# Put-off sums, weight halving and q normalising on VectorE, and an end staged tile by tile: a cross-attention and feed-forward kernel on eight cores

## The chip, the cores and the metric

One Trainium2 chip; the kernel runs on all 8 cores, and core c takes batch c of 8. No core talks to another, the weights are repeated on each. The time is the device time of the slowest core in microseconds (us). Before the change it was 287.38 us, the median of 3 runs (286.49 to 287.89).

## The reference

```python
x = x + xattn(layernorm(x), ctx)        # x (8, 256, 256), ctx (8, 1601, 128)
x = x + ffn(layernorm(x))
# xattn: 16 heads of 128
q = rmsnorm(h @ Wq, gq); k = rmsnorm(ctx @ Wk, gk); v = ctx @ Wv   # per head
out = softmax(q k' / sqrt(128)) v;  out @ Wo
# ffn: inner width 1024
bitlinear(x, w, b) = act_quant(rms_norm(x)) @ weight_quant(w).T + b  # 8-bit rows, ternary weights
h = gelu(silu(bitlinear(x, w1, b1))); h = layer_norm(h) * g + b
out = bitlinear(h, w2, b2)
```

## The kernel before, in words

A core holds x as two tiles of 128 rows, and its context as 13 tiles of 128 rows (NT; the last has 65). The 16 heads go in four groups g of four heads (512 columns) and in 8 units u of two heads (2 x 256 queries, so again 512 columns). A unit takes 13 steps, 104 in all, numbered n.

Float32 products are made from bfloat16 halves: an operand's upper half is its own upper 16 bits or a copy, its lower half ("_lo") is made by a subtraction, and a product is three matmuls (hi hi, hi lo, lo hi; `product`, L1061 to L1063).

A step n does on TensorE (PE): the scores of tile n+3 (`scores`), the jobs listed in `AT[n]`, then the sum of softmax weights times context of tile n (`weighted`). On ScalarE (ACT): two exponentials of 256 columns into p_f (L534). On VectorE (DVE): the lower half of p_f (`p_lower`, L672) and, ahead of the jobs, its addition into acc (`add_up`, L824), from which the softmax's sums come. VectorE and ScalarE take the jobs of `AT[n-3]` in their step n.

The jobs: "k" projects a context tile for a group of heads, only to get the norms of k (ScalarE squares each head with a sum, L478, or copies one square for VectorE to reduce, L471 and L750, for the six tiles in `BY_VECTOR`); "q" projects x; "turn" transposes a unit's q and ScalarE and VectorE split it (`turn_upper`; `turn_lower`, L792); "wk" takes it through Wk' to qp, split by `qp_upper` and `qp_lower`; "wvo" makes Wv Wo; "den" and "out" finish a unit (`take_out`, L847). Jobs of the loop share three PSUM banks in turn, so the third job after one waits until that one's bank was read. The list `BEFORE` runs ahead of the loop (the opening). Square roots are chains of about ten small VectorE instructions, in the loop woven in two per step from a generator called `fill` (`q_scales`, `k_scales`).

GpSimd (POOL) makes the lower halves of the weights (L390, L394, L399), two lower halves of the context (L413), multiplies q by its norms (L409, all units but the first), and adds the last bias to x_res (L420), which it may start when the first layer's 8-bit rows of that tile are written. SyncE (SP) issues nearly all loads; ScalarE issues the two of g_rows at its start.

The end (feed-forward) handles two tiles t: hidden values (L915), tanh and silu (L577, L922), gelu with sums (L583), variance (L589), centring and scaling (L935, L948), its maximum (L950), rounding to 8 bits, one half of the columns by VectorE (L882, L883) and one by ScalarE (L600, L602), transposes (L1244), the down product (L1255) and the output (L971).

## Time and profile before

| what | value |
|---|---|
| median of the runs | 287.38 us |
| the profiled execution | 285.82 us |
| its span on the slowest core (core 4) | 283.9 us |
| spans of the cores | 279.8 to 283.9 us |
| granted TensorE clock, mean of core 4 | 0.937 |
| DMA, mean over the span | 48 GB/s |

The span runs from the first to the last instruction of a core; 1.9 us of the profiled execution lie around it. Engines: PE is TensorE's matmuls, PEld its weight loads, DVE VectorE, ACT ScalarE, POOL GpSimd, SP SyncE. A line such as L824 is that line of the kernel before; a helper's line (L672 is `lower`, L450 is `copy`) serves many operations, and the tile names tell them apart. A busy matmul of 512 columns is listed with some 0.38 us, but in a stretch without waits the next begins 0.216 us behind it.

### The profile page before, as it was taken

The page shows a single profiled execution, that of the slowest core. Times are in us where ns is not written, and L with a number is a line of the kernel's source. Part 1 is how long each engine was busy: PE and PEld are TensorE (multiplying, and loading weights), DVE is VectorE, ACT ScalarE, POOL GpSimd, SP SyncE. Part 2 cuts the span into 40 slices and gives each one's busy share as a digit, 9 for nine tenths or more (in the row PEclk, how much of TensorE's full clock was granted, in tenths as well). Part 3 has the DMA queues.
Part 4 walks back from the last instruction along what each step waited for, and adds up shares of the span by engine and source line. Part 5 has one row for each costly group of instructions (what it writes and reads, how often), then busy time and mean ns, then how long its engine had stood idle before and what let it go on. Part 6 is the DMA issues. An engine that isn't in the chain of part 4 may idle for free.

```text
span 283.9 us, 4213 instructions; the slowest of 8 cores (279.8 to 283.9 us)
## 1 busy us (share of the span) xinstructions
PE 239.7 (84%) x1155; PEld 116.0 (41%) x1177; DVE 230.5 (81%) x501; ACT 214.0 (75%) x738; POOL 34.8 (12%) x36
## 2 busy tenths in 40 slices
PE   8287895999889799999799999999999999845025
PEld 2123341444445344544354445456555445411013
DVE  0548999958769964778879888899998989899794
ACT  1149777799976799899967877789899995517553
POOL 2040454300305100002040000030000000020000
PEclk9669997999999999999999999999999999998655
DMA  3889980000000000000000000750000000000001
GB/s 67 214 222 306 327 280 2 0 3 0 0 1 3 0 0 1 2 0 0 5 0 0 0 2 1 235 211 0 0 2 1 0 3 0 0 0 0 0 1 37
DMA packets 5892, 13.69 MB, mean 48 GB/s; under 512 B 429, under 2 KB 2926, under 8 KB 5358
## 3 DMA queue, kind: packets, MB, share of 16 engines
q1 hardware_dynamic: 5582, 13.31, 15.2%
q10 hardware_dynamic: 288, 0.13, 0.3%
q8 instruction: 9, 0.15, 0.2%
q14 instruction: 13, 0.11, 0.1%
HBM read 13.17 MB, written 0.26 MB: 47 GB/s over the span
## 4 chain that ended last, share of the span: by engine, by line
PE 59%; DVE 20%; ACT 8%; issue 5%; DMA 5%; POOL 1%; DVEq 0%; SPq 0%; ACTq 0%; POOLq 0%
PE bank L1063 16%; PE bank L1061 16%; PE bank L1062 15%; DMA wq_all<-in_Wq 5%; DVE acc L824 4%; ACT squares_out L478 3%; PE bank L1215 3%; DVE p_lo L672 3%; ACT p_f L534 2%; PE bank L1141 2%; PE bank L1104 1%; PE bank L1255 1%; PE bank L1101 1%; DVE qT_lo L792 1%; DVE x_res L847 1%
## 5 line engine op out<-in xcount | busy, mean ns | idle before, releaser
L534 ACT ACTIVATE p_f<-bank,guard,rk 128x256 f32<-128x256 f32 (+1 forms) x208 | 107.9, 590 | 25.3 <-PE bank L1063 20.4
L672 DVE TENSOR_TENSOR p_lo<-p_f 128x512 bf16<-128x512 f32 (+1 forms) x92 | 67.8, 738 | 23.2 <-ACT p_f L534 22.7
L824 DVE TENSOR_TENSOR acc<-acc,p_f 128x512 f32<-128x512 f32 (+1 forms) x88 | 66.9, 760 | 1.5 <-ACT p_f L534 0.6
L478 ACT ACTIVATE squares_out<-bank 128x128 bf16<-128x128 f32 x216 | 57.9, 325 | 2.6 <-PE bank L1063 2.5
L478 ACT ACTIVATION_READ_ACCUMULATOR squares_out<-bank 128x1 f32 x216 | 51.2, 259 | 0.0
L1063 PE MATMUL bank<-qp_hi,cT_lo 128*128 128x512 bf16 (+1 forms) x104 | 39.3, 378 | 0.2
L1062 PE MATMUL bank<-qp_lo,cT_hi 128*128 128x512 bf16 (+1 forms) x100 | 38.0, 380 | 0.4
L1061 PE MATMUL bank<-qp_hi,cT_hi 128*128 128x512 bf16 (+1 forms) x97 | 36.9, 380 | 0.9 <-DVE qp_lo L672 0.8
L1063 PE MATMUL bank<-p_f,c_lo 128*128 128x512 bf16 (+1 forms) x91 | 35.5, 390 | 0.1
L1061 PE MATMUL bank<-p_f,c_hi 128*128 128x512 bf16 (+1 forms) x88 | 34.4, 391 | 0.6 <-ACT o_f L450 0.5
L1062 PE MATMUL bank<-p_lo,c_hi 128*128 128x512 bf16 (+1 forms) x91 | 34.6, 380 | 0.3
L1061 PE MATMUL bank<-wk_f,cT_hi 128*128 128x512 bf16 x50 | 19.6, 393 | 7.8 <-DVE qT_lo L792 6.4
L409 POOL TENSOR_TENSOR qf<-qf,rq 128x512 f32<-128x512 f32 x7 | 9.8, 1410 | 95.6 <-DVEq L767 95.6
L1062 PE MATMUL bank<-wk_lo,cT_hi 128*128 128x512 bf16 x52 | 19.9, 382 | 0.9 <-ACT squares_out L478 0.8
L1063 PE MATMUL bank<-wk_f,cT_lo 128*128 128x512 bf16 x51 | 20.0, 392 | 0.0
L1062 PEld LDWEIGHTS bank<-qp_lo,cT_hi 128*128 128x128 bf16 (+1 forms) x104 | 10.1, 97 | 15.6 <-issue 3.9
L1061 PEld LDWEIGHTS bank<-qp_hi,cT_hi 128*128 128x128 bf16 (+1 forms) x104 | 10.2, 98 | 15.1 <-issue 2.9
L1063 PEld LDWEIGHTS bank<-qp_hi,cT_lo 128*128 128x128 bf16 (+1 forms) x104 | 10.2, 98 | 12.5 <-issue 0.3
L847 DVE SCALAR_TENSOR_TENSOR x_res<-bank,rec,x_res 128x256 f32<-128x256 f32 x32 | 13.9, 475 | 1.0 <-PE bank L1063 0.8
L1063 PEld LDWEIGHTS bank<-p_f,c_lo 128*128 128x128 bf16 (+1 forms) x92 | 8.8, 96 | 12.1 <-issue 0.3
L1061 PEld LDWEIGHTS bank<-p_f,c_hi 128*128 128x128 bf16 (+1 forms) x92 | 9.0, 97 | 9.8 <-ACT o_f L450 1.4
L1062 PEld LDWEIGHTS bank<-p_lo,c_hi 128*128 128x128 bf16 (+1 forms) x92 | 9.0, 98 | 9.1 <-issue 0.6
(185 smaller groups left out, 369.9 us busy)
## 6 DMA issues: line engine op xcount, KB each, us to landing
wq_all<-in_Wq SPq DMA_DIRECT2D x4, 512.0 KB, 15.9
wo_f<-in_Wo SPq DMA_DIRECT2D x1, 2048.0 KB, 16.9
wk_f<-in_Wk SPq DMA_DIRECT2D x4, 256.0 KB, 11.9
wvT<-in_WvT SPq DMA_DIRECT2D x1, 1024.0 KB, 13.2
wq_all<-in_w1T SPq DMA_DIRECT2D x1, 1024.0 KB, 7.4
wq_all<-in_w2T SPq DMA_DIRECT2D x1, 1024.0 KB, 10.2
ctx_f<-in_ctx SPq DMA_DIRECT2D x1, 768.0 KB
wkT_f<-in_WkT SPq DMA_DIRECT2D x1, 768.0 KB, 10.1
```

The costliest lines, as they stand in the source:

```text
L409: pool.tensor_tensor(q4, q4, r4, ALU.mult).then_inc(q_normed, 1)
L478: ins = act.activation(squares_out[:, n % 2, h], src[:, h], ACT.Square, accum_out=sums[:, j:j + 1])
L534: e = act.activation(p_f[0:rows, t, q], bank[0:rows, s, q], ACT.Exp, scale=rk[0:rows, g, at + j:at + j + 1], bias=guard[0:rows, 1:2])
L672: dve.tensor_tensor(dst, src, hi, ALU.subtract).then_inc(made, 1)
L792: dve.scalar_tensor_tensor(out=qT_lo[:, i % 2, :], in0=bank[:, bank_at(j), :], scalar=g_col[:, 0:1], in1=qT_hi[:, i % 2, :], op0=ALU.mult, ...
L824: dve.tensor_tensor(acc[0:rows, u % 2, :], a, p_f[0:rows, t, :], ALU.add).then_inc(added, 1)
L847: ins = dve.scalar_tensor_tensor(out=x_res[:, c % QT, :], in0=bank[:, bank_at(i), j * DIM:(j + 1) * DIM], scalar=rec[:, u % 2, c:c + 1], i ...
L1061: pe.matmul(dst, a_hi, b_hi, start=start, stop=False)
L1062: pe.matmul(dst, a_hi, b_lo, start=False, stop=False)
L1063: return pe.matmul(dst, a_lo, b_hi, start=False, stop=stop)
L1141: last = pe.matmul(dst[:, a * DIM:(a + 1) * DIM], wvT[:, h * C:(h + 1) * C], wo_f[:, h, :], start=True, stop=True)
L1215: last = pe.matmul(dst, ctx_f[0:rows, t, :], p_f[0:rows, t, :], start=start, stop=stop)
```

## The change

- VectorE's additions into acc come behind the jobs of a step, not ahead of them; those of steps 1 to 12 of the first unit are put off and made two per step in steps 7 to 12. `fill` runs three pieces per step, not two.
- The lower halves of groups 1 to 3 of Wq and WkT and of groups 2 and 3 of Wk, and the normalising of q for units 2 to 7, go from GpSimd to VectorE, at set steps; the context's second lower half too (tiles 6 to 12, in step 5; the cut was at 5).
- Opening: the fifth k tile comes ahead of the first turn, the k norms' chain is cut in two around the first qp, the idle matmuls are set anew, ScalarE squares tiles 10 and 12 itself, the loads of g_rows wait for x.
- End: the last unit's sum is copied and split in two halves of 256 columns; silu of tile 0 comes ahead of the hidden values of tile 1; gelu of tile 0 ahead of tanh of tile 1; the last bias waits for the first tile's variance; ScalarE rounds all of tile 0, and VectorE 5/8 of tile 1.

```diff
-    IDLE_WORK = {("q", 0, 0): 2, ("turn", 0, 0): 2, ("scores", 0, 0): 3}
+    IDLE_WORK = {("q", 0, 0): 2, ("turn", 0, 0): 3, ("scores", 0, 0): 1}
+    C_CUT = 6
+    ADD_FROM = 7
...
-    BEFORE = [("x", 0, 0), ("x", 1, 0), ("q", 0, 0), ("q", 1, 0)] + [("k", t, g) for t, g in k_all[:4]]
-    BEFORE += [("turn", 0, 0)] + [("k", t, g) for t, g in k_all[4:6]] + [("wk", 0, 0)] + [("k", t, g) for t, g in k_all[6:early_k]]
+    BEFORE = [("x", 0, 0), ("x", 1, 0), ("q", 0, 0), ("q", 1, 0)] + [("k", t, g) for t, g in k_all[:5]]
+    BEFORE += [("turn", 0, 0)] + [("k", t, g) for t, g in k_all[5:6]] + [("wk", 0, 0)] + [("k", t, g) for t, g in k_all[6:early_k]]
...
+    WK_LO_AT = [None, None] + [min(n - 2 for n in AT if any(j[0] == "k" and j[2] == g for j in AT[n])) for g in range(2, G4)]
...
-    BY_VECTOR = [j for j in SQUARES if j in [("k", t, 0) for t in (1, 4, 6, 8, 10, 12)]]
+    BY_VECTOR = [j for j in SQUARES if j in [("k", t, 0) for t in (1, 4, 6, 8)]]
...
+        Q_CUT = (0, 5)
...
# GpSimd
-                pool.wait_ge(f_q1_made[t], 1)
+                pool.wait_ge(f_varied[0], 1)
...
-            split_ctx(0, 0, K_PART)
             pool.wait_ge(rk_made, 1)
             normalise_q(1)
-            split_ctx(1, K_PART, NT)
+            split_ctx(0, 0, C_CUT)
             wk_lower(1)
-            pool.wait_ge(qT_lo_made, 2)
-            wq_lower(1)
-            wkT_lower(1)
-            wk_lower(2)
-            for g in range(1, G4):
-                normalise_q(2 * g)
-                normalise_q(2 * g + 1)
...
# ScalarE
-                copy(o_f[:, u % 2, :], bank[:, BANK_O, :]).then_inc(o_copied, 1)
+                for q in (slice(0, SQ), slice(SQ, W)) if u == LAST else (slice(0, W),):
+                    copy(o_f[:, u % 2, q], bank[:, BANK_O, q]).then_inc(o_copied, 1)
...
+            act.wait_ge(ld["x"], 16)
             act.dma_start(g_rows[:, 0, :], gq.partition_broadcast(P)).then_inc(ld["g"], 16)
...
-            for t in range(QT):
-                for c in range(FH):
-                    tanh(t, c)
-            for t in range(QT):
-                gelu(t)
-                variance(t)
+            for c in range(FH):
+                tanh(0, c)
+            gelu(0)
+            for c in range(FH):
+                tanh(1, c)
+            variance(0)
+            gelu(1)
+            variance(1)
             y_squares(0)
             quantise_right(0)
+            q2_turned(0)
             y_squares(1)
-            q2_turned(0)
             quantise_right(1)
             q2_turned(1)
...
# VectorE: new normalised(i), wk_lower(g), wq_lower(g), wkT_lower(g), each one tensor_tensor as on GpSimd
-                elif JOBS[i] == ("k", K_PART - 1, 0):
-                    whole(k_scales(0, K_PART, 0))
+                elif JOBS[i] == ("turn", 0, 0):
+                    early = k_scales(0, K_PART, 0)
+                    for _ in range(6):
+                        next(early)
                 elif JOBS[i] == ("wk", 0, 0):
+                    whole(early)
                     cT_lower(2)
-                    c_upper(0, K_PART)
-            c_upper(K_PART, NT)
+                    c_upper(0, C_CUT)
...
+            def adds_at(n):
+                if n < ADD_FROM or n >= STEPS:
+                    return []
+                if n < 2 * ADD_FROM - 1:
+                    return [(0, w) for w in (2 * (n - ADD_FROM) + 1, 2 * (n - ADD_FROM) + 2)]
+                return [(n // NT, n % NT)] if n % NT else []
...
                     p_lower(u, t)
-                    if t:
-                        add_up(u, t)
-                    if t == NT - 1:
-                        acc_lower(u)
+                for g in range(1, G4):
+                    B = 2 * g * NT
+                    if n == (4 if g == 1 else B - 10):
+                        wkT_lower(g)
+                    if n == (4 if g == 1 else B - 22):
+                        wq_lower(g)
+                    if g > 1 and n == WK_LO_AT[g]:
+                        wk_lower(g)
+                if n == 5:
+                    c_upper(C_CUT, NT)
+                    dve.wait_ge(c_hi_made, 2)
+                    lower(c_lo[:, C_CUT:NT, :], ctx_f[:, C_CUT:NT, :], c_hi[:, C_CUT:NT, :], c_split)
...
-                        fill = chain(fill, q_scales(g))
+                        fill = chain(fill, q_scales(g), normalised(2 * g), normalised(2 * g + 1))
                     i += 1
-                for _ in range(2):
+                for v, w in adds_at(n):
+                    add_up(v, w)
+                    if w == NT - 1:
+                        acc_lower(v)
+                for _ in range(3):
                     next(fill, None)
...
-            for t in range(QT):
-                for c in range(FH):
-                    ffn_silu(t, c)
-            whole(ffn_mean(0))
+                if t == 0:
+                    for c in range(FH):
+                        ffn_silu(0, c)
+            mean = ffn_mean(0)
+            next(mean)
+            ffn_silu(1, 0)
+            whole(mean)
+            ffn_silu(1, 1)
...
# TensorE: weighted() waits for the context's second half at tile C_CUT; the last unit's output products wait for their own half of o
```

## Rows read from the trace of the kernel before

**Rows 1.** The page: busy time of each engine, its share, its instructions.
```profile
PE 239.7 (84%) x1155; PEld 116.0 (41%) x1177; DVE 230.5 (81%) x501; ACT 214.0 (75%) x738; POOL 34.8 (12%) x36
```

**Rows 2.** Windows: stretch, length, busy us of PE, PEld, DVE, ACT, POOL, clock, DMA.
```profile
60.00:75.00 15.00, 14.94 (x69) 6.95 (x68) 11.80 (x24) 14.37 (x74) 2.88 (x2) 1.00 0.01 2
75.00:97.00 22.00, 18.55 (x102) 9.62 (x102) 18.23 (x35) 16.92 (x70) 4.95 (x3) 1.00 0.01 1
97.00:120.00 23.00, 22.82 (x118) 10.96 (x119) 15.82 (x28) 21.24 (x97) 0.00 (x0) 1.00 0.00 1
...
132.00:155.00 23.00, 21.14 (x112) 10.96 (x113) 20.37 (x38) 18.92 (x80) 6.11 (x4) 1.00 0.01 1
```

**Rows 3.** Timeline of the opening: start, length, engine, line, tiles; wait in brackets.
```profile
29.96 0.69 DVE L672 TENSOR_TENSOR qp_lo<-bank,qp_hi 128x512 bf16<-128x512 f32 x1
...
31.09 0.82 DVE L672 TENSOR_TENSOR cT_lo<-wT,cT_hi 128x640 bf16<-128x640 f32 x1
...
32.01 0.39 PE L1061 MATMUL bank<-wk_f,cT_hi 128*128 128x512 bf16 x1 [0.48 <-issue]
...
35.21 2.58 POOL L413 TENSOR_TENSOR c_lo<-ctx_f,c_hi 128x1024 bf16<-128x1024 f32 x1
...
36.31 2.02 DVE L672 TENSOR_TENSOR p_lo<-p_f 128x512 bf16<-128x512 f32 x1
```

**Rows 4.** Timeline of steps 5 to 7 of the first unit, where PE stands.
```profile
44.57 1.02 ACT L534 ACTIVATE p_f<-bank,guard,rk 128x256 f32<-128x256 f32 x2 [3.65 <-DVEq L775]
...
46.63 0.61 PE L1061 MATMUL bank<-wk_f,cT_hi 128*128 128x512 bf16 x1 [3.44 <-DVE qT_lo L792]
```

**Rows 5.** Windows around that stand.
```profile
47.50:48.50 1.00, 1.00 (x4) 0.41 (x3) 1.00 (x1) 1.00 (x10) 1.00 (x1) 0.50 0.00 0
...
50.00:51.00 1.00, 1.00 (x6) 0.48 (x5) 1.00 (x2) 0.58 (x2) 1.00 (x2) 1.00 0.00 0
```

**Rows 6.** Groups by form: busy us, mean ns, idle before.
```profile
L824 DVE TENSOR_TENSOR acc<-acc,p_f 128x512 f32<-128x512 f32 x80 | 61.5, 768 | 1.5 <-ACT p_f L534 0.6
...
L784 DVE TENSOR_TENSOR qf<-qf,rq 128x512 f32<-128x512 f32 x1 | 0.7, 692 | 0.2 <-DVEq L767 0.2
...
L935 DVE SCALAR_TENSOR_TENSOR p_f<-p_f,f_nm,wk_f 128x1024 f32<-128x1024 f32 x2 | 2.6, 1282 | 0.2 <-DVE f_nm L931 0.2
```

**Rows 7.** Timeline: the stands of PE in the second, third and fifth unit.
```profile
77.83 0.38 PE L1062 MATMUL bank<-wk_lo,cT_hi 128*128 128x512 bf16 x1 [0.84 <-ACT squares_out L478]
...
79.09 0.68 DVE L824 TENSOR_TENSOR acc<-acc,p_f 128x512 f32<-128x512 f32 x1
...
80.49 0.40 PE L1061 MATMUL bank<-wk_f,cT_hi 128*128 128x512 bf16 x1 [0.75 <-DVE qT_lo L792]
...
92.62 1.52 DVE L824 TENSOR_TENSOR acc<-acc,p_f 128x512 f32<-128x512 f32 x1
...
94.86 0.40 PE L1061 MATMUL bank<-wk_f,cT_hi 128*128 128x512 bf16 x1 [1.47 <-DVE qT_lo L792]
...
141.48 0.40 PE L1061 MATMUL bank<-wk_f,cT_hi 128*128 128x512 bf16 x1 [0.75 <-DVE qT_lo L792]
```

**Rows 8.** Timeline of the last unit's end and the first layer.
```profile
246.89 0.28 PE L1061 MATMUL bank<-wvo_hi,o_f 128*128 128x256 bf16 x1 [0.76 <-DVE o_lo L672]
...
253.62 1.51 POOL L420 TENSOR_TENSOR x_res<-x_res,b_bc 128x256 f32<-128x256 f32 x2 [64.71 <-DVE f_q L883]
...
254.40 0.76 DVE L722 SCALAR_TENSOR_TENSOR f_h<-f_h 128x1 f32<-128x1 f32 x2
```

**Rows 9.** Timeline of the second layer, to the end.
```profile
269.69 0.81 ACT L600 ACTIVATE p_f<-p_f,round_up,f_f 128x512 f32<-128x512 f32 x1 [1.64 <-DVEq L953]
...
270.61 0.15 DVE L941 TENSOR_SCALAR f_nv<-f_var 128x1 f32<-128x1 f32 x1
...
281.17 0.48 DVE L971 SCALAR_TENSOR_TENSOR xln<-bank,f_s,x_res 128x256 f32<-128x256 f32 x1 [0.63 <-PE bank L1255]
```

**Rows 10.** DMA issues: KB, median us from issue to landing.
```profile
g_rows<-in_gk ACTq DMA_DIRECT2D x1, 64.0 KB, 8.7
```

More of the change, by code:

```diff
@@ L830, in o_lower @@
             def o_lower(u):
-                dve.wait_ge(o_copied, u + 1)
-                lower(o_lo[:, u % 2, :], o_f[:, u % 2, :], o_hi[:, u % 2, :], o_split)
+                for i, q in enumerate((slice(0, SQ), slice(SQ, W)) if u == LAST else (slice(0, W),)):
+                    dve.wait_ge(o_copied, u + 1 + i)
+                    lower(o_lo[:, u % 2, q], o_f[:, u % 2, q], o_hi[:, u % 2, q], o_split)
             def reciprocals(j, u):
@@ L953, in ffn_y @@
                 dve.sem_inc(f_scale_made[t], 1)
-                for ins in quantise(f_q2[:, t, 0:W], f_b[:, t, 0:W], f_a[:, t, 0:W], f_f2[:, col]):
-                    if ins is not None:
-                        ins.then_inc(f_q2_made[t], 1)
-                    yield
+                a = Q_CUT[t] * P
+                if a:
+                    for ins in quantise(f_q2[:, t, 0:a], f_b[:, t, 0:a], f_a[:, t, 0:a], f_f2[:, col]):
+                        if ins is not None:
+                            ins.then_inc(f_q2_made[t], 1)
+                        yield
             def ffn_scale2(t):
@@ L1155, in through_wvo @@
             def through_wvo(i, u, s):
[L1156 removed]
+                pe.wait_ge(o_split, u + 1 + (s if u == LAST else 0))
                 pe.wait_ge(wvo_lo_made, u + 1)
@@ L1208, in weighted @@
                     pe.wait_ge(o_copied, u)
-                if u == 0 and t in (0, K_PART):
+                if u == 0 and t in (0, C_CUT):
                     pe.wait_ge(c_split, 1 if t == 0 else 2)
```

39 lines of the change are left out of this document (27 added, 12 removed).

## The prediction, made before the changed kernel was run

> **What bounds the kernel now.** I read the page's busy times first [rows 1]: PE, DVE and ACT all stand between 75% and 84%, so no engine's total decides and the stages have to be read one by one. The windows [rows 2] do that. From 60 to 75 us PE is busy 14.94 of 15.00 and ACT 14.37: both are full. From 97 to 120 PE is full. In 75 to 97 PE has 3.45 us free and in 132 to 155 1.86, and in just these two GpSimd works (4.95 and 6.11 us). So in the loop PE sets the time, with ACT close behind until about 80 us, and only what PE waits for can be won. Then the timelines: where PE stands, and for whom. The largest stand is at 43 to 46.6: PE waits 3.44 us for the split of the second turn (qT_lo), and ACT has waited 3.65 us for the roots of the k norms, both on DVE [rows 4]. After it the granted clock is 0.50 (1.2 GHz), from 46.6 to about 49.9, and 1.00 (2.4 GHz) again from 50 us [rows 5]. The next are 0.75, 1.47 and 0.75 us, all on qT_lo [rows 7]. The end is a chain of DVE and ACT with PE mostly idle [rows 8, 9].
>
> **Why DVE is late.** A GpSimd instruction from 35.21 to 37.79 (2.58 us) lies across a p_lo begun at 36.31 that takes 2.02 us and ends at 38.33, 0.54 behind it [rows 3]. The 80 additions of full tiles take 768 ns in the mean where one without a neighbour takes 0.68 [rows 6, 7]; the one at 92.62 takes 1.52. An operation of DVE with two inputs in SBUF thus waits until GpSimd's is over. The Trainium skill says this in "SBUF — State Buffer", section "SBUF: two separate sides": the pair of ports is an exclusive lock, the first holds it for its whole instruction and the other fully blocks. By that rule, the trace agrees.
>
> **The change part by part.**
>
> *Work moved to DVE.* Six normalisings at 0.69 (the one that DVE does now [rows 6]) are 4.15; three halves of Wq, 128x1024, at 1.28 (L935, the nearest two-input row) 3.85; three of WkT and two of Wk at 0.69, 3.45; the context's 128x896 about 1.13 and its cast some 0.6 more than one cut would add, but the cast is there now too. Sum 12.6; two reductions fewer (0.67 each) leave 11.3 us. What goes: 4.95 + 6.11 + 2.88 us of GpSimd in the windows, plus some 8 before 60 us, of which DVE lost what it had ready. With 88 ns on 80 additions alone (7.0) and about as much on p_lo, o_lo and the rest, some 15 us. So DVE's total hardly moves, to -4 us; bounds: +11 if nothing of the blocking goes, -4. In 75 to 97, 97 to 120 and 132 to 155 DVE has 3.8, 7.2 and 2.6 us free [rows 2], so this work is hidden; without that cover each us would be a us.
>
> *Opening, to step 5.* DVE now does, behind the first turn's split at about 27.5: six of ten root pieces (0.21 each), qp_lo (to 29.7, now begun at 29.96 [rows 3]), four pieces (30.5), the last part of cT. Scores can begin 0.9 us earlier, but k tiles 8 and on need cT_lo, which took 0.82 at 31.09 and let PE on at 32.01 [rows 3]. The roots' end also frees GpSimd's first normalising, some 1.1 us, just before that cT_lo. If it slips in, cT_lo comes at 32.7 and ACT's squares of tile 8 start 0.7 later than now; if not, they start as now or earlier. From there ACT is the chain: tiles 8 and 9 (1.5 us; four squarings follow one another every 0.25), exponentials of step 1 (1.0), tiles 10 and 11 (2.0; one was a copy of 0.6 before), step 2 (1.0), tile 12 (1.0), step 3, the turn's copy (0.7), step 4: 9.2 us, to 42.6. DVE has its roots ready at 42.3 because six additions and the 2.58 us of GpSimd are out of the way, and the turn's split at 43.6. Step 5's exponentials start at 42.6 instead of 44.57, and PE meets the turn's bank at 43.6 instead of 46.63, with almost no stand, so the slow clock behind it goes: eight matmuls that took 0.42 each and not 0.216, 1.65 us [rows 4, 5]. For ACT that makes 2.9 us by step 9 and 3.5 to 4.1 when the small waits for a slow PE are gone. The better case is 5.0. I take 4.0. Between there and 75 us both PE and ACT are full [rows 2], so the 4.0 are carried, not added to.
>
> *Put-off sums.* In steps 7 to 12 DVE has p_lo, two additions, three pieces: at most 2.4 us a step, against 2.0 to 2.6 of PE and ACT. It falls back by about 1.7 us at step 12, where PE takes a p_lo some four us after it is made. Cost nothing; without that cover 1.7.
>
> *Additions behind the jobs, no GpSimd.* The turn's split at 79.69 comes 0.6 earlier, as the addition of 79.09 (0.68) stands ahead of it; the same at 141.48; the 1.47 at 94.86 is DVE's lateness by blocked instructions and goes [rows 7]. 0.6 + 0.6 + 1.4 and some 0.4 of small ones: 3.0. Bounds 1.2 and 3.5. What is next: PE waits for ACT's squares, 0.84 us before 77.83 [rows 7] and 0.74 at 138, which stay.
>
> *The loads of g_rows.* They start at 8.3 instead of 0.7 and took 8.7 us to land [rows 10]. DVE needs them at 18.4, and may have them 1.3 us later free of charge; they should land at 17 to 18. Bounds: 0.8 us won for x and Wq, 2 lost. I take 0.
>
> *End.* (a) Halves of o: a copy and a subtraction of 256 columns, 0.4 each, in place of 0.6 and 0.7: PE starts 0.5 before 246.89 [rows 8]. (b) The bias (1.51 us from 253.62) lies on the root of the first layer: two pieces take 0.76 where 0.25 is usual [rows 8]; away from there 0.85. (c) The same 1.51 us now start with the first variance, when DVE is at centring and then at the root of the second layer. Part of that root waits for gelu of tile 1 anyway; I price what is left at 0.4 (0 to 1.0), and the new order of silu and gelu wins 0.1 to 0.3. (d) Rounding tile 0 wholly on ScalarE: DVE starts tile 1's root at 269.75 instead of 270.61 [rows 9], 0.86. Tile 0 gets its transposes at 272.1 instead of 270.75 but its down product at 273.4 instead of 276.1, as its copies no longer stand behind tile 1's squares. So PE is free for tile 1's transposes by 276.5 (now 277.78), and the last output starts 1.55 before 281.17 [rows 9], (d)'s 0.86 in it. Sum 0.5 + 0.85 - 0.25 + 1.5 = 2.6; bounds 1.5 and 3.5.
>
> By the rule of the Trainium skill on the shared ports ("SBUF — State Buffer", section "SBUF: two separate sides"), (c) would be paid fully if GpSimd starts first, which speaks against moving the bias there.
>
> **The sum.** 4.0 + 3.0 + 0 + 2.6 = 9.6 us. The profiled execution would be 285.8 - 9.6 = 276.2; the median of the runs is 1.6 above it, so 277.8.
>
> **The rivals.**
> A. *The opening gives almost nothing* (about 0.5): GpSimd slips ahead of more than one DVE operation, or ACT, with two more full squarings (1.0 us) and nothing to spare until 80 us, stays the chain and PE's win is idle time. For it: ACT at 14.37 of 15. Against: the 3.65 us that ACT itself waited. Time: 277.8 + 3.5 = 281.3. 0.17.
> B. *All is won*: the better opening, 3.5 in the loop, 3.5 at the end, 0.5 by the loads: 12.5, so 274.9. 0.13.
> C. *The bias blocks the second root by the exclusive lock*: 1.0 to 1.5 in place of 0.4, everything else as forecast. It is the lock of [rows 3] on the chain of [rows 8]: 277.8 + 0.9 = 278.7. The page named above is its source as a rule. 0.15.
> D. *Slower: the loads of g_rows land late.* They queue behind the 512 KB of Wq and all that SyncE has issued by 8.3 us, and DVE's chain to the first roots stands behind them. Nothing is lost until 19.7 us, then us for us; with the loop and the end as forecast the gain is gone from 29.3 on, and at 32 us the time is 290. Against: 8.7 us is the slower of the two now. 0.03.
> E. *DVE becomes the loop's bound*: the full 11.3 us appear, half of it lies on the path (5.6) and what GpSimd's absence wins there is lost in waits for p_lo; less the end's 2.6 that is +3: 290.4. Against: DVE's free time in [rows 2]. 0.04.
> F. *The change moves idle time only*: PE's waits for qT_lo come back as waits for ACT's squares, and the end wins its lower bound, 1.5: 285.9. 0.05.
> The forecast itself holds the rest, 0.43.
>
> **How the numbers follow.** About 0.5% (1.4 us) is what a measurement of this kernel can tell from no change. Faster by more than that: forecast, A, B and C, 0.88; within it F, 0.05; slower D and E, 0.07. The range from 274.5 to 282.5 takes in B, C, A and the bounds of the terms.
>
> **What would show it right or wrong.** In the changed trace: the wait of PE for qT_lo near 43 to 47 is under 1 us and the clock stays at 1.00 there; step 5's exponentials start near 42.6; additions of 128x512 take 0.68 in the mean; GpSimd is idle from about 37 us to the second layer; no wait of PE over 1 us from 75 to 155; the last weighted sum ends near 238.5 (245.5 now); from there to the last output 33 us and not 35.7; the root pieces behind the first variance show whether the bias blocks them. Wrong: a wait of DVE on g_rows near 18 us, or a new wait of PE for p_lo or ACT for acc in steps 4 to 14.

## The result, and the profile after

The changed kernel takes 275.0 us in the median, the kernel before 286.9 in the same comparison: a ratio of 0.9586 with the interval 0.9507 to 0.9665, so 11.9 us faster where 9.6 were forecast. The profiled execution took 274.69 us, with a span of 272.9 on its slowest core (core 5; core 4 with 283.9 before). In the mean of the eight cores of the two profiles the gain is smaller, 10.8 us (282.0 to 271.2): in the later comparisons, on other chips, the kernel before has medians of 285.5 to 286.1, so about one of the 11.9 us may belong to this comparison. Some executions are slow, with one die at a lower clock, and the medians of the changed kernel, e_addsfirst, b_end and e_bias_sq hold one such each (274.7, 276.1, 283.6 and 273.7 us without it), while the ratios and the mean spans below hold none.

Rows of the page of the changed kernel: busy time, the chain of waits, then two groups (busy us, mean ns). They answer to [rows 1, 6].

```profile
PE 238.4 (87%) x1176; PEld 115.6 (42%) x1176; DVE 225.7 (83%) x513; ACT 215.1 (79%) x753; POOL 10.6 (4%) x21
...
PE 67%; DVE 13%; ACT 10%; DMA 6%; issue 4%; DVEq 0%; ACTq 0%
...
L669 DVE TENSOR_TENSOR p_lo<-p_f 128x512 bf16<-128x512 f32 (+1 forms) x92 | 64.3, 699 | 18.1 <-ACT p_f L526 16.8
...
L845 DVE TENSOR_TENSOR acc<-acc,p_f 128x512 f32<-128x512 f32 (+1 forms) x88 | 60.0, 682 | 1.6 <-ACT p_f L526 0.7
```

GpSimd fell from 34.8 to 10.6 us, and DVE, which took over its work, fell from 230.5 to 225.7: an addition takes 682 ns in place of 768. New on the chain is DMA, with 6%.

The same stretches of the changed kernel as in [rows 2] (stretch, length, busy us of PE, PEld, DVE, ACT, POOL, clock, DMA), and one more around the second turn.

```profile
42.50:43.50 1.00, 1.00 (x6) 0.38 (x4) 1.00 (x3) 1.00 (x4) 0.00 (x0) 1.00 0.03 12
...
60.00:75.00 15.00, 13.90 (x72) 6.55 (x71) 13.19 (x31) 14.39 (x74) 0.00 (x0) 1.00 0.00 1
75.00:97.00 22.00, 22.00 (x114) 11.41 (x113) 18.00 (x34) 18.11 (x70) 0.00 (x0) 1.00 0.01 1
97.00:120.00 23.00, 23.00 (x118) 11.12 (x116) 17.25 (x36) 21.74 (x106) 0.00 (x0) 1.00 0.00 1
132.00:155.00 23.00, 22.81 (x116) 11.47 (x115) 18.51 (x34) 19.12 (x73) 0.00 (x0) 1.00 0.00 1
```

Where PE had 3.45 and 1.86 us free it has 0.00 and 0.19. From 60 to 75 PE now has 1.10 us free, and ACT is the fuller of the two, with 14.39. DVE is still 4 to 6 us short of full from 75 us on, so what it took over is hidden in these stretches. It is not hidden everywhere. In steps 65 to 78 the changed kernel takes 22.18 us, the kernel before 21.65, in the mean of the cores; DVE is busy for 21.43 us of it, and the only wait of PE is one for p_lo. The windows of that stretch, core 5:

```profile
171.90:194.10 22.20, 21.99 (x118) 11.44 (x117) 21.43 (x44) 19.33 (x39) 0.00 (x0) 1.00 0.32 107
```

The waits of PE between 28 and 236 us in the changed kernel, core 5 (us in all, times, longest):

```profile
PE bank L1112 <- issue: 2.1, 1, 2.1
PE bank L1112 <- ACT squares_out L470: 1.3, 2, 0.8
PE bank L1112 <- ACT o_f L442: 0.5, 1, 0.5
PE bank L1112 <- DVE wvo_lo L669: 0.4, 1, 0.4
PE bank L1112 <- DVE qT_lo L813: 0.2, 1, 0.2
PE bank L1112 <- DVE p_lo L669: 0.2, 1, 0.2
```

and the first of them in the kernel before, core 4, 30 to 245 us:

```profile
PE bank L1061 <- DVE qT_lo L792: 6.4, 4, 3.4
PE bank L1062 <- ACT squares_out L478: 0.8, 1, 0.8
PE bank L1061 <- DVE qp_lo L672: 0.8, 1, 0.8
PE bank L1061 <- ACT squares_out L478: 0.7, 1, 0.7
```

The four waits for the turns' splits, 6.4 us, have become one of 0.2; the waits for ACT's squares have stayed, as forecast. The new 2.1 us is k tile 8, which stands for cT_lo; its rows are in the timeline of the opening of the changed kernel, core 5:

```profile
9.69 0.40 PE L1151 MATMUL bank<-wq_all,xlnT_hi 128*128 128x512 bf16 x1 [0.51 <-DVE xlnT_lo L669]
...
16.73 1.06 DVE L689 TENSOR_TENSOR g_rows<-g_rows 128x128 f32<-128x128 f32 x1 [4.67 <-DMA g_rows<-in_gk]
...
21.98 1.11 PE L1173 MATMUL bank<-ident,qf 128*128 128x128 f32 x4 [5.46 <-DVE qf L781]
...
27.86 0.38 PE L1112 MATMUL bank<-qp_hi,cT_hi 128*128 128x512 bf16 x1
...
28.42 1.04 POOL L415 TENSOR_TENSOR qf<-qf,rq 128x512 f32<-128x512 f32 x1 [10.78 <-DVEq L772]
28.50 1.31 DVE L676 CAST cT_hi<-wT 128x640 bf16<-128x640 f32 x1 [0.21 <-DVE rk L708]
...
29.84 0.82 DVE L669 TENSOR_TENSOR cT_lo<-wT,cT_hi 128x640 bf16<-128x640 f32 x1
...
30.77 0.39 PE L1112 MATMUL bank<-wk_f,cT_hi 128*128 128x512 bf16 x1 [2.10 <-issue]
...
42.16 0.40 PE L1112 MATMUL bank<-wk_f,cT_hi 128*128 128x512 bf16 x1 [0.25 <-DVE qT_lo L813]
```

Three things are to be seen. The first projection starts at 9.69, where it started between 12.0 and 15.3 before. DVE then stands 4.67 us for g_rows, and PE 5.46 behind it. GpSimd's normalising slips in at 28.42, just ahead of a cast of DVE that takes 1.31 us; on the other seven cores it is the same (1.31 or 1.32). The table has four points, each the mean of the eight cores in one profiled execution: the first projection, the first scores, from there to the copy of the last unit's o (the loop), and from that copy to the end of the span. The first column names the kernels of the next section.

| kernel | median us (ratio to before) | first projection | first scores | loop | end |
|---|---|---|---|---|---|
| before | 286.9 | 13.72 | 28.79 | 215.05 | 38.20 |
| changed | 275.0 (0.9586) | 9.81 | 26.56 | 208.57 | 36.07 |
| b_wait | 283.83 (0.9939) | 9.57 | 27.46 | 214.30 | 38.03 |
| e_nowait | 276.68 (0.9704) | 13.32 | 27.20 | 209.75 | 36.38 |
| e_guard | 274.6 (0.962) | 9.26 | 26.10 | 208.21 | 36.00 |
| e_gorder | 272.65 (0.9545) | 9.10 | 25.37 | 208.41 | 36.38 |
| e_cT | 274.17 (0.9601) | 9.85 | 26.79 | 207.58 | 35.94 |
| e_pool | 276.76 (0.9712) | 9.37 | 27.25 | 210.43 | 36.45 |
| e_addsfirst | 276.92 (0.9694) | 9.25 | 26.42 | 209.52 | 36.42 |
| e_noputoff | 275.16 (0.9634) | 9.22 | 26.77 | 209.01 | 36.33 |
| e_three | 280.85 (0.9852) | 9.28 | 26.45 | 213.85 | 36.32 |
| b_end | 283.93 (0.9953) | 13.15 | 28.49 | 214.61 | 36.34 |
| e_bias_sq | 274.27 (0.9592) | 9.47 | 26.56 | 208.46 | 35.88 |
| e_best3 | 271.25 (0.9503) | 9.27 | 24.59 | 207.67 | 35.68 |

The medians come from comparisons on different chips, so a difference of about 1 us between two of them is not read by itself. The loop column has a scatter too, and it lies in the loop's first steps: from the exponentials of step 0 to those of step 2 the cores of the changed kernel need between 6.5 and 7.7 us. Behind step 8 all cores of one kernel agree within 0.15 us, but for b_wait (0.6) and e_three (1.7). So the second table cuts the same profiles at the start of a step's first exponential, in the mean of the eight cores (us from the start to step 8, and so on; the last column is the mean span of the eight cores over the executions that the ratios use).

| kernel | to step 8 | 8 to 10 | 10 to 103 | 103 to the end | mean span |
|---|---|---|---|---|---|
| before | 50.69 | 4.81 | 185.48 | 41.06 | 281.5 to 281.8 |
| changed | 45.94 | 3.75 | 182.58 | 38.94 | 271.5 |
| b_wait | 48.76 | 4.63 | 185.51 | 40.89 | 280.0 |
| e_nowait | 47.77 | 3.75 | 182.57 | 39.25 | 273.2 |
| e_guard | 45.13 | 3.75 | 182.57 | 38.88 | 270.6 |
| e_gorder | 44.62 | 3.75 | 182.55 | 39.25 | 269.6 |
| e_cT | 45.20 | 3.75 | 182.57 | 38.81 | 270.4 |
| e_pool | 46.08 | 3.75 | 184.99 | 39.28 | 273.7 |
| e_addsfirst | 45.60 | 3.75 | 183.74 | 39.29 | 272.8 |
| e_noputoff | 45.93 | 4.41 | 182.58 | 39.16 | 271.8 |
| e_three | 45.83 | 4.62 | 186.98 | 39.17 | 276.7 |
| b_end | 49.98 | 4.81 | 185.45 | 39.21 | 280.0 |
| e_bias_sq | 45.83 | 3.75 | 182.59 | 38.73 | 270.6 |
| e_best3 | 43.09 | 3.75 | 182.55 | 38.54 | 268.3 |

The first of these columns scatters between the cores of one kernel by 1.3 to 5.3 us; its mean is uncertain by about 0.5. Between steps 8 and 103 0.1 us is read as an effect.

### The profile page after: what moved, and what is told of

Same layout as the page of the kernel before. It is cut to its first block, busy times and chain, and to the rows that moved or that the text cites. A ratio compares the mean times of both kernels' runs of the same rounds, so it can differ in the third digit from the quotient of the medians.

```text
span 272.9 us, 4242 instructions; the slowest of 8 cores (269.3 to 272.9 us)
## 1 busy us (share of the span) xinstructions
PE 238.4 (87%) x1176; PEld 115.6 (42%) x1176; DVE 225.7 (83%) x513; ACT 215.1 (79%) x753; POOL 10.6 (4%) x21
## 4 chain that ended last, share of the span: by engine, by line
PE 67%; DVE 13%; ACT 10%; DMA 6%; issue 4%; DVEq 0%; ACTq 0%
PE bank L1112 19%; PE bank L1114 18%; PE bank L1113 18%; ACT squares_out L470 5%; DMA g_rows<-in_gk 4%; PE bank L1266 4%; ACT p_f L526 3%; PE bank L1192 2%; DMA x_res<-in_x 1%; DVE p_lo L669 1%; PE bank L1173 1%; DVE p_f L937 1%; PE bank L1152 1%; PE bank L1151 1%; PE bank L1155 1%
## 5 line engine op out<-in xcount | busy, mean ns | idle before, releaser
L669 DVE TENSOR_TENSOR p_lo<-p_f 128x512 bf16<-128x512 f32 (+1 forms) x92 | 64.3, 699 | 18.1 <-ACT p_f L526 16.8
L470 ACT ACTIVATE squares_out<-bank 128x128 bf16<-128x128 f32 x224 | 60.9, 341 | 1.2 <-PE bank L1114 1.1
L845 DVE TENSOR_TENSOR acc<-acc,p_f 128x512 f32<-128x512 f32 (+1 forms) x88 | 60.0, 682 | 1.6 <-ACT p_f L526 0.7
L470 ACT ACTIVATION_READ_ACCUMULATOR squares_out<-bank 128x1 f32 x224 | 54.8, 274 | 0.0
L1113 PE MATMUL bank<-qp_lo,cT_hi 128*128 128x512 bf16 (+1 forms) x104 | 39.3, 378 | 0.0
L1112 PE MATMUL bank<-qp_hi,cT_hi 128*128 128x512 bf16 (+1 forms) x104 | 39.3, 377 | 0.0
L1112 PE MATMUL bank<-p_f,c_hi 128*128 128x512 bf16 (+1 forms) x92 | 35.7, 388 | 0.7 <-ACT o_f L442 0.5
L1112 PE MATMUL bank<-wk_f,cT_hi 128*128 128x512 bf16 x52 | 20.7, 397 | 4.7 <-issue 2.5
L1114 PEld LDWEIGHTS bank<-qp_hi,cT_lo 128*128 128x128 bf16 (+1 forms) x104 | 10.1, 97 | 12.3
L1114 PEld LDWEIGHTS bank<-p_f,c_lo 128*128 128x128 bf16 (+1 forms) x92 | 8.8, 96 | 11.9
L1297 PE MATMUL bank<-identb,f_q 128*128 128x128 bf16 x16 | 2.0, 308 | 13.3 <-ACT f_q L596 12.2
```

The costliest lines, as they stand in the source:

```text
L470: ins = act.activation(squares_out[:, n % 2, h], src[:, h], ACT.Square, accum_out=sums[:, j:j + 1])
L669: dve.tensor_tensor(dst, src, hi, ALU.subtract).then_inc(made, 1)
L845: dve.tensor_tensor(acc[0:rows, u % 2, :], a, p_f[0:rows, t, :], ALU.add).then_inc(added, 1)
L1112: pe.matmul(dst, a_hi, b_hi, start=start, stop=False)
L1113: pe.matmul(dst, a_hi, b_lo, start=False, stop=False)
L1114: return pe.matmul(dst, a_lo, b_hi, start=False, stop=stop)
```

## The experiments

### The loads of g_rows

b_wait: the kernel before with the changed kernel's wait ahead of the two loads, and nothing else.

```diff
+            act.wait_ge(ld["x"], 16)
             act.dma_start(g_rows[:, 0, :], gq.partition_broadcast(P)).then_inc(ld["g"], 16)
```

> The kernel before with only that wait added (the loads of g_rows wait for x). Theory: x lands near 4 us, the first projection starts near 9 to 11, VectorE stands 2 to 5 us for g_rows, the first scores start some 2 us earlier than before, and all of it is carried to the end: about 285 us against 287, ratio 0.993. Rival (what starts earlier meets the same late VectorE at the second turn, whose backlog sets the time): 287, ratio 1.0.

Measured: 283.83 us, ratio 0.9939 (0.9915 to 0.9963). x lands at 3.3 to 4.1 us on all cores, before at 6.7 to 8.3; the first projection starts 4.2 us earlier in the mean; DVE, which didn't stand for g_rows before, stands 1.8 to 5.0 us. Some 1.7 us are left of 4.2: the theory held. e_nowait takes the wait out of the changed kernel.

> The changed kernel with one line undone: ScalarE issues the loads of g_rows at its start and no longer waits for x. Theory: that one wait is what made x land at 3.7 to 4.5 us instead of 6.7 to 8.3, at the price of g_rows landing late (VectorE stands up to 4.7 us for it). Without it x and Wq land as before (first projection at 12 to 15 us), VectorE has no wait for g_rows, the first scores start at 29 to 30 us on the slowest core instead of 27.9, and the time is 2 us above the changed kernel: about 277. Rival: the early landing comes from this execution's luck or from something else in the change; then x lands at 3.7 to 4.5 here too and, with g_rows in time, the kernel is 2 to 3 us faster than the changed one: about 272.

Measured: 276.68 us, 0.9704 (0.9642 to 0.9765), so the wait is worth about 1.7 by the medians here too, and 1.8 by the mean spans. On seven cores the scores start at 26.1 to 27.3 without it, hardly later than with it; most of the loss shows a little later, in the steps that wait for DVE's chain, and by step 8 it is 1.8 us in the mean (47.77 against 45.94). Core 4 sets the time. Timeline of that core in e_nowait:

```profile
15.49 0.58 PE L1150 MATMUL bank<-wq_all,xlnT_hi 128*128 128x512 bf16 x1 [3.11 <-DMA wq_all<-in_Wq]
...
18.60 0.28 DVE L688 TENSOR_TENSOR g_rows<-g_rows 128x128 f32<-128x128 f32 x1
```

PE waits there 3.11 us for Wq's first quarter, and g_rows have long been there. The wait exchanges a late x and Wq for late g_rows and brings the cores closer together: first projections 8.99 to 11.11 in place of 12.7 to 15.5.

e_guard moves the chain that needs g_rows behind the normalising of the first turn's q.

```diff
                     wk_lower0()
-                    whole(scales_and_guard())
...
                     normalise_first()
+                    whole(scales_and_guard())
```

> The changed kernel with the chain that needs g_rows (scales_and_guard) moved on VectorE behind the roots and the normalising of the first q, so that the late g_rows hold only the first turn's copy. Theory: VectorE's stand of 1.4 to 4.7 us on g_rows goes and the first turn's transposes start 2 to 4 us earlier, at 17 to 19; ScalarE's copy needs g_rows (landed by 15 to 16.7, four small instructions behind it), so scores start at about 25 instead of 27.9, and the time is 272 to 273. Rival: the loads of WkT, of the context and of cT come next and bind within 1 us; then 274 to 275.

Measured: 274.6 us, 0.962 (0.9567 to 0.9673); the rival was right. The first turn starts at 17.0 to 19.7 and not at 19.6 to 22.0, but the scores only 0.46 us earlier in the mean (0.8 by step 8). Timeline of e_guard, core 5:

```profile
20.76 0.69 ACT L442 ACTIVATE qT_hi<-bank,g_col 128x512 bf16<-128x512 f32 x1 [0.84 <-DVEq L693]
...
22.71 0.39 PE L1112 MATMUL bank<-wk_f,cT_hi 128*128 128x512 bf16 x1 [2.38 <-issue]
23.12 0.74 DVE L813 SCALAR_TENSOR_TENSOR qT_lo<-bank,g_col,qT_hi 128x512 bf16<-128x512 f32 x1
```

The turned q needs g_col as well, and on DVE its split now stands behind the guard's chain and a part of cT. The stand was moved, not removed.

e_gorder has SyncE issue the two loads, ahead of the bulk that isn't needed yet.

```diff
             load_wk(0)
+            sp.dma_start(g_rows[:, 0, :], gq.partition_broadcast(P)).then_inc(ld["g"], 16)
+            sp.dma_start(g_rows[:, 1, :], gk.partition_broadcast(P)).then_inc(ld["g"], 16)
             sp.dma_start(cT_f[:, b:SK], ctxT[:, b:]).then_inc(ld_cT[1], 16)
...
-            act.wait_ge(ld["x"], 16)
-            act.dma_start(g_rows[:, 0, :], gq.partition_broadcast(P)).then_inc(ld["g"], 16)
-            act.dma_start(g_rows[:, 1, :], gk.partition_broadcast(P)).then_inc(ld["g"], 16)
```

> The changed kernel with the two loads of g_rows issued by SyncE behind x, the first quarter of Wq, the first columns of the context and the first quarter of Wk, and ahead of the rest, instead of by ScalarE when x has landed. In the changed kernel VectorE stands 1.4 to 4.7 us for g_rows, 3.0 in the mean of the cores; in the kernel without the wait for x it doesn't stand, but x and Wq are 3.5 us late. Theory (g_rows are late because the context's rows and the rest stand ahead of them in the queues, and x is late only when they go first): x lands at 3.5 to 4.5 us, the first projection starts at 9 to 10.5, VectorE waits under 1 us for g_rows, the first turn starts 2 to 3 us earlier than the changed kernel's 20.7 in the mean; some of this is lost behind, as in the experiment with the guard's chain moved, so the first scores come 1 to 2.5 us earlier than 26.6 and the median is 272.7 to 274. Rival (the loads of g_rows are slow by themselves, many small pieces, wherever they are issued): they land about 9 to 11 us after their issue at 3 us, at 12 to 14 us, which VectorE's chain from 12 us on still meets; or they take their time from Wq, the first projection starts at 11 to 13 us; the first scores stay within 0.7 of 26.6 and the median at 275.

Measured: 272.65 us, 0.9545 (0.9525 to 0.9565). x lands at 3.4 to 4.0 and DVE's stand is 1.3 us in the mean of the cores (0.1 to 2.55), in place of 3.2. The DMA issues (KB, us to landing) of core 4 in e_gorder, then of core 5 in the changed kernel:

```profile
g_rows<-in_gk SPq DMA_DIRECT2D x1, 64.0 KB, 9.5
```
```profile
g_rows<-in_gk ACTq DMA_DIRECT2D x1, 64.0 KB, 11.9
```

Each side was half right. The second load stays slow, as the rival said: on the eight cores it takes 8.0 to 10.8 us, in the changed kernel 10.6 to 12.3, and it lands at 12.4 to 14.8 in place of 14.8 to 16.7. But it does not hold up x or Wq, and the first scores come 1.2 us earlier (1.3 by step 8). The changed kernel was not run in this comparison; e_noputoff was, which differs from it in one number and takes 275.16 us.

### The work moved to VectorE, the additions behind the jobs, the putting-off

e_pool puts the halving and the normalising back on GpSimd, in the order of before.

```diff
# GpSimd
+            pool.wait_ge(qT_lo_made, 2)
+            wq_lower(1)
+            wkT_lower(1)
...
# VectorE
-                        fill = chain(fill, q_scales(g), normalised(2 * g), normalised(2 * g + 1))
+                        fill = chain(fill, q_scales(g))
```

> The changed kernel with the moved work back on GpSimd: lower halves of Wq and WkT for groups 1 to 3, of Wk for 2 and 3, and the normalising of q for units 2 to 7. The put-off sums, the opening and the end stay as changed. Theory: GpSimd's blocking is what made VectorE late for the turns' splits; additions of 128x512 take 0.76 us in the mean again and not 0.68, PE's waits for qT_lo between 60 and 155 us come back in part (1.5 to 3 us), and the time is 277 to 279. Rival (the new order of the additions alone took the waits away): 275, with slow additions but no waits of PE.

Measured: 276.76 us, 0.9712 (0.9673 to 0.9751), a little under the theory's 277 to 279; the loop is 1.9 us longer, so the rival is out. Steps 20 to 26 take 1.07 us more than in the changed kernel and steps 39 to 52 1.73 more, steps 65 to 78, where DVE was full, 0.37 less. The additions in e_pool:

```profile
L858 DVE TENSOR_TENSOR acc<-acc,p_f 128x512 f32<-128x512 f32 (+1 forms) x88 | 61.9, 703 | 1.6 <-ACT p_f L539 0.6
```

703 ns and not 768: even with GpSimd at work, the order of the changed kernel keeps most additions out of its way (in e_three, with the old order, it is 741). The waits of PE from 50 to 236 us, core 1 of e_pool:

```profile
PE bank L1117 <- DVE qT_lo L826: 1.9, 1, 1.9
PE bank L1117 <- DVE x_res L882: 0.9, 1, 0.9
PE bank L1117 <- DVE wvo_lo L682: 0.9, 1, 0.9
```

e_addsfirst keeps the putting-off, but does a step's additions ahead of its jobs.

```diff
                     p_lower(u, t)
+                for v, w in adds_at(n):
+                    add_up(v, w)
...
-                for v, w in adds_at(n):
-                    add_up(v, w)
                 for _ in range(3):
                     next(fill, None)
```

> The changed kernel with the additions ahead of the jobs of each step again, put off as in the changed one. Theory: only the turns' splits that have an addition ahead of them come 0.6 us later, some three of them felt by PE: 1.2 to 1.8 us, time 276.2 to 276.8. Rival: without GpSimd VectorE is early enough, and the order is worth nothing: 275.

Measured: 276.92 us, 0.9694 (0.9633 to 0.9755); the loop 0.95 us longer, and PE's waits for the turns' splits in the profile are 0.7 and 0.7 again, as in [rows 7]. Steps 13 to 20 take 0.60 us more on every core, and steps 39 to 52 too: the 0.6 of each such stand in the prediction is this addition. The theory was right.

e_noputoff sets ADD_FROM = 1 in place of 7.

> The changed kernel with the additions of a unit's tiles no longer put off (they begin with step 1, one each step, behind the jobs as in the changed kernel). The prediction put the putting-off at a cost of nothing and named no gain by itself. Theory (the putting-off is what clears VectorE between 31 and 41 us, so that the roots of the k norms and the second turn's split are early): the six additions of 0.68 us, 4.1 us in all, fall ahead of those; the wait of TensorE for the split of the second turn is 2 to 3 us again near 42 us, the stretch from the first scores to the copy of the last o is 210 to 211 us in place of 208.6, the median 276.5 to 278. Rival (with GpSimd out of the way VectorE has room for them anyway): the stretch stays within 0.5 of 208.6 us, the median stays at 275.

Measured: 275.16 us, 0.9634 (0.9612 to 0.9655). The loop is 209.01, within 0.5 of the changed kernel's, and the median stays, as the rival said. But the 0.44 is not noise: steps 8 to 10 take 4.41 us in place of 3.75 on every core (4.40 to 4.42), no later stretch differs, and PE's wait for the second turn's split is 0.9 us in place of 0.25. So the theory's mechanism is there, at 0.66 us and not at 2 to 3. The last run undoes the three together: e_pool's edit, e_addsfirst's and ADD_FROM = 1.

> The changed kernel with three parts of the change undone together: the halving and normalising are back on GpSimd, the additions stand ahead of the jobs, and none is put off. What stays of the change is the order in the opening (the roots begun ahead of the first turn, squares shared out otherwise, the cut of the context), the wait for x, and the end. In the mean of the cores the stretch from the first scores to the copy of the last o is 215.05 us before and 208.57 us changed; one at a time the three cost 1.86, 0.95 and 0.44 us. Theory (they add up, and about half of the 6.5 us of the stretch comes from the order in the opening): the stretch is 211.5 to 212.5, the median 278 to 279.5. Rival (they cover for each other: putting off pays only where GpSimd blocks, and GpSimd's blocks meet additions that stand ahead): the stretch is 213.5 to 215, the median 280 to 282.

Measured: 280.85 us, 0.9852 (0.9803 to 0.9901); the loop is 213.85, 5.3 us longer, where the three singly give 1.9 + 0.95 + 0.4 = 3.25. The rival was right, they cover for each other, but by less than these sums say, as they hold the scatter of the first steps. Behind step 8 it is 5.3 us together (0.87 + 4.40) and 4.2 singly (2.41 + 1.16 + 0.66). Of this difference of 1.1 some 0.6 comes from cores 2, 3 and 4 of e_three alone: behind a stand of PE of 2.13 us their granted clock is 0.50 (136 to 138 us on core 3, 138 to 140 on the others), and steps 39 to 52 take 1.67 us longer than on the other five. The stretch that shows the covering best is the same on every core within 0.01 us:

| steps 20 to 26 | us |
|---|---|
| before | 14.42 |
| changed, e_addsfirst, e_noputoff | 12.72 |
| e_pool | 13.79 |
| e_three | 14.42 |

Here the old order of the additions costs nothing without GpSimd's work; with it and without the putting-off it costs 0.63. Up to step 8 the three together cost nothing that shows (45.83 against 45.94). Timeline of e_three, core 0, at the second turn:

```profile
41.67 0.69 DVE L682 TENSOR_TENSOR p_lo<-p_f 128x512 bf16<-128x512 f32 x1
42.28 0.69 DVE L858 TENSOR_TENSOR acc<-acc,p_f 128x512 f32<-128x512 f32 x1
42.88 0.74 DVE L826 SCALAR_TENSOR_TENSOR qT_lo<-bank,g_col,qT_hi 128x512 bf16<-128x512 f32 x1
...
43.69 0.40 PE L1117 MATMUL bank<-wk_f,cT_hi 128*128 128x512 bf16 x1 [1.01 <-DVE qT_lo L826]
43.71 2.27 POOL L400 TENSOR_TENSOR wq_lo<-wq_all 128x1024 bf16<-128x1024 f32 x1 [8.64 <-DVE qT_lo L826]
44.14 2.38 DVE L858 TENSOR_TENSOR acc<-acc,p_f 128x512 f32<-128x512 f32 x1
45.94 1.48 POOL L405 TENSOR_TENSOR wkT_lo<-wkT_f 128x512 bf16<-128x512 f32 x1
46.45 1.52 DVE L682 TENSOR_TENSOR p_lo<-p_f 128x512 bf16<-128x512 f32 x1
```

The addition of 42.28 stands ahead of the split that PE waits for, and as soon as GpSimd has something to do, the next addition takes 2.38 us: it begins after GpSimd's instruction and ends 0.54 behind it. With the additions out of these steps neither happens.

e_cT: GpSimd's first normalising waits until cT_lo is complete, one line ahead of it.

```diff
+            pool.wait_ge(cT_lo_made, 3)
             pool.wait_ge(rk_made, 1)
             normalise_q(1)
```

> The changed kernel with one wait more on GpSimd: its first normalising waits until the last part of cT's lower half is made (cT_lo_made 3), so that it can't take the ports just ahead of that cast and subtraction. Theory: the cast takes 0.5 us and not 1.31, k tile 8 starts 0.8 us earlier after the first scores, ScalarE is the chain from there, and 0.8 us are won to the end: 274.2 (fast runs against the changed kernel's). Rival: the same blocking only moves to the context's halves and the first p_lo, which the second turn waits for: 275.

Measured: 274.17 us, 0.9601 (0.9553 to 0.9648). The median is the theory's, but by the ratios it can't be told from the changed kernel's. The stretches can: the loop is 1.0 us shorter, all of it between the first scores and the exponentials of step 2 (7.24 us in place of 8.20 in the mean), and the mean span is 1.1 lower. The rival said no gain. Timeline of e_cT, core 1:

```profile
27.59 0.49 DVE L677 CAST cT_hi<-wT 128x640 bf16<-128x640 f32 x1 [0.21 <-DVE rk L709]
28.11 0.83 DVE L670 TENSOR_TENSOR cT_lo<-wT,cT_hi 128x640 bf16<-128x640 f32 x1
...
29.02 1.29 POOL L415 TENSOR_TENSOR qf<-qf,rq 128x512 f32<-128x512 f32 x1 [13.43 <-DVE cT_lo L670]
```

The cast takes 0.49 us without GpSimd beside it, 1.31 with it. So it wasn't cT_lo that was blocked, as the prediction had it, but the cast ahead of it.

### The end

b_end: the kernel before with the changed end alone (o's halves, the order of silu, gelu and variance, the bias behind the first variance, tile 0 rounded on ScalarE).

> The kernel before with the changed end alone (halves of o, silu and gelu tile by tile, the bias behind the first variance, ScalarE's larger share of the rounding). Theory: the end is worth what the two traces show from the copy of o to the last instruction, 38.4 to 36.3 us: 2.1 us, so 284.0 against 286.1, ratio 0.993. Rival: part of it hung on the loop's change; under 1 us, 285.3.

Measured: 283.93 us, 0.9953 (0.993 to 0.9976), which is 1.3 us, between theory and rival; the mean span falls by 1.6, and by the table the stretch behind the copy of o is 1.9 shorter in the mean. e_bias_sq is the changed kernel with the bias moved behind the squares of tile 0's second layer:

```diff
-                pool.wait_ge(f_varied[0], 1)
+                pool.wait_ge(f_squared[0], 1)
```

> The changed kernel with the last bias on GpSimd let go by the square sums of the first tile of the second layer (f_squared) instead of by its variance. Theory: GpSimd's 1.9 us no longer lie on the root and mean; the mean of tile 1 takes 0.15 us and not 0.73, ScalarE's wait ahead of the second variance falls by 0.6, and the end is 0.5 to 0.7 shorter: 274.4. It now lies beside a reduction, which has one SBUF input and is not blocked. Rival: it only moves onto another part of VectorE's chain (the small instructions of the scale): no gain, 275.

Measured: 274.27 us, 0.9592 (0.95 to 0.9684): too close for the median to tell. The profile tells: from the first hidden operation to the first output of the second layer's root it is 9.12 us on core 0 in place of 9.69, and on all eight cores 9.11 to 9.13 in place of 9.67 to 9.70. The theory was right. The row that pays, in the changed kernel, core 5:

```profile
252.51 1.90 POOL L426 TENSOR_TENSOR x_res<-x_res,b_bc 128x256 f32<-128x256 f32 x2 [218.20 <-ACT p_f L582]
...
253.17 0.15 DVE L963 TENSOR_SCALAR f_nv<-f_var 128x1 f32<-128x1 f32 x1
253.69 0.73 DVE L952 TENSOR_TENSOR f_nm<-f_sum 128x1 f32<-128x1 f32 x1 [0.36 <-ACT p_f L576]
```

and in e_bias_sq, core 0:

```profile
253.31 0.16 DVE L952 TENSOR_TENSOR f_nm<-f_sum 128x1 f32<-128x1 f32 x1 [0.36 <-ACT p_f L576]
```

One operation on 128x1 waits until GpSimd's bias is over (252.51 + 1.90 = 254.41, 253.69 + 0.73 = 254.42), and the mean of tile 1 and the root with it. By the Trainium skill's "SBUF — State Buffer", section "SBUF: two separate sides", the second to come is fully blocked; this trace agrees, for an operation with two inputs. The one with a scalar, at 253.17, takes its usual 0.15 beside GpSimd.

### A version from the experiments

e_best3: the edits of e_gorder, e_cT and e_bias_sq together.

> The changed kernel with three edits at once: g_rows issued by SyncE as in the run before this one, GpSimd's first normalising waiting for the last part of the context's transposed lower half, and the bias waiting for the squares of tile 0's second layer. Theory: they lie in different stretches and add up: 1 to 2 us at the first scores, 1.0 in the loop (208.6 to 207.6 in the mean of the cores, as the run with that wait alone showed), 0.6 at the end: 272.0 to 273.2. Rival (the loads give nothing): 273.5 to 274.3.

Measured: 271.25 us, 0.9503 (0.9466 to 0.954), the fastest here, and below what was expected. First scores at 24.59, the loop 207.67, the end 35.68: each edit shows in its own stretch, 2.0, 0.9 and 0.4 us. By step 8 2.85 us are won, where e_gorder and e_cT give 1.3 and 0.7; the difference of 0.8 is no more than the uncertainty of the means that it is worked out from, as the cores of e_best3 reach step 8 at 41.4 to 45.9 us.

## Why the prediction was right, and where it was off

It said 277.8 with a range from 274.5 to 282.5; 275.0 lies at the lower edge, at the time of rival B, though not by B's sum. In the mean of the cores, cut where the terms of the sum begin and end, it came out like this:

| term | forecast | measured | from |
|---|---|---|---|
| loads of g_rows | 0 | 1.8 | to step 8, e_nowait less changed |
| opening, with the stand at the second turn | 4.0 | 4.0 | to step 10, before less e_nowait |
| additions, no GpSimd | 3.0 | 2.9 | steps 10 to 103 |
| end | 2.6 | 2.1 | behind step 103 |
| sum | 9.6 | 10.8 | |

Two of these agree partly by luck: the third is a sum of 3.4 won and 0.5 lost, and the loss was not forecast; the reason given for the second is in part not the one that the runs show (both below). Between the slowest cores of the two profiles, 2.85 us were won at the first scores (30.71 to 27.86), 6.0 in the loop (214.8 to 208.8) and 2.1 behind it (38.4 to 36.3).

**The loads of g_rows (forecast 0, bounds 0.8 won and 2 lost): the mis-sized term.** Worth 1.7 us by b_wait and by e_nowait, twice the upper bound. The prediction took their landing at 17 to 18 us, where it costs nothing, and the gain for x and Wq as at most 0.8. It let the loads start at 8.3 us, x's landing before, and so took for given what the loads themselves had caused. It was the other way on both sides: x landed 3 to 4 us earlier, all of DVE's chain to the first projection with it, and since the roots of q are then ready earlier too, g_rows were late although they landed at 14.8 to 16.7. The time when an operand is needed was read from a schedule that the same edit moved. Rival D rested on late loads, and "a wait of DVE on g_rows near 18 us" was to be a sign of failure; the wait came, at 12 to 17 us, and the kernel was faster none the less.

**The opening, to step 5 (forecast 4.0).** The size was right: to step 8 e_nowait is 2.9 us ahead of the kernel before (50.69 less 47.77), where 2.9 were forecast by step 9, and the stretch from 8 to 10 gives 1.06 more (4.81 to 3.75). But the prediction has DVE's roots ready early "because six additions and the 2.58 us of GpSimd are out of the way". In e_three the additions are back in these steps, and step 8 comes as early as in the changed kernel. So the additions were not it; what remains is the rest of the opening's order, which no run undoes: the cut of the context and its second half on DVE, the roots in two parts, the fifth k tile ahead of the first turn, the sharing of the squares, the idle matmuls, and the second part of cT's lower half, which the changed kernel makes two jobs earlier. 0.9 us were forecast ahead of the first scores. Between e_nowait and before, both without the wait, the way from the first projection to the scores is 13.89 in place of 15.07: 1.2. From the first scores to step 5's exponentials 12.8 us were forecast (29.8 to 42.6) and some 12.8 came (27.86 to 40.7 in the timeline, in place of 13.86). GpSimd did slip ahead, and cT_lo came 2.8 us behind the first scores, forecast 2.9. PE's stand for the second turn is 0.25 us, and the granted clock stays at 1.00 behind it, where [rows 5] had 0.50.

**Work moved to DVE (forecast 4 us less of busy time, bounds -4 and +11, hidden).** 4.8 less between the two profiles, a little beyond the bound, which was the forecast itself. It is hidden but for steps 65 to 78, where the changed kernel loses 0.53 us; 0.37 of it comes back when GpSimd does this work again (e_pool). That is rival E's mechanism, at a small size, in one stretch.

**Additions behind the jobs, no GpSimd (forecast 3.0).** With the opening's part behind the first scores 6.1 were forecast for the loop, and 6.0 came between the slowest cores, 6.5 in the mean. The stands that the prediction names gave what it said or more: steps 13 to 20 are 0.61 us shorter (forecast 0.6), 20 to 26 1.70 (1.4), 39 to 52 1.13 (0.6). The signs held: 682 ns, GpSimd idle from 34.3 us to 252.5, no wait of PE over 0.8 from 75 to 155, the waits for ACT's squares still there.

**Put-off sums (forecast: cost nothing).** They cost nothing, and they win 0.66 us in steps 8 to 10 (e_noputoff), where PE would otherwise stand 0.9 us for the second turn's split. The prediction counted them among the reasons why DVE's roots are ready early; for the steps up to 8 they are not needed (e_noputoff, e_three).

**The end (forecast 2.6).** From the copy of o to the last output it is 33.6 us in place of 35.7, forecast 33.0, so 2.1. (a) and (b) together were to give 1.35 up to the first hidden operation and gave 0.9. Timeline of the changed kernel, core 5:

```profile
246.17 1.43 DVE L937 SCALAR_TENSOR_TENSOR p_f<-bank,f_s,b_bc 128x512 f32<-128x512 f32 x2 [0.66 <-PE bank L1283]
```

With the root early, DVE now waits 0.66 us for the up product: the gain ran into the next operand. (c) was forecast to cost 0.4 and win 0.1 to 0.3 by the order; it cost 0.57 (e_bias_sq), and as the stretch grew by 0.12 only, the order won some 0.45. (d), with what follows, was to give the rest of 1.5 and gave 1.3 (15.65 to 14.34), 1.1 in the mean of the cores.

**What stays open.** In the mean of the two profiles 10.8 us are won. The loads have 1.8 of them by an experiment. The order of the opening has some 2.9 up to step 8, the largest part, and no experiment of its own. Behind step 8 4.0 are won; undoing the three parts of e_three costs 5.3 there, so these parts carry all of it, and the rest of the change does not help there without them. The end has 2.1, by b_end 1.3 to 1.9. Why e_three is slower than the kernel before behind step 8 (191.6 against 190.3 us) stays open too: most of it lies in steps 39 to 52, where PE waits 2.13 us for the turn's split (core 0), in place of 0.75 [rows 7].

## What to carry to other kernels

When an edit makes a stretch start earlier, read again when each of its operands is needed: the slack of the old schedule is gone (g_rows), and a gain ends at the next operand (the up product). Parts that clear the same engine before the same deadline cover for each other: undo them singly and together before any is called worthless, and compare stretch by stretch, as the scatter of the first loads hides what a later stretch shows to a few hundredths of a us. A small load that is needed early belongs behind what is needed earlier and ahead of the bulk in the same queue, rather than behind a wait on another engine; here that was worth 1.2 us at the first scores.
